# Feature tile of a DLRM interaction: slots outside, samples inside

**Trace summary.** One profiled execution on the slowest core, in us unless ns is written; L12 is line 12 of the kernel. 1 busy time (PEld: TensorE's weight loads), 2 busy tenths in 40 slices (PEclk: granted clock), 3 DMA queues, 4 the chain that ended last, 5 costly groups with the idle time before them and its releaser, 6 DMA issues.

```text
span 117.5 us, 3367 instructions
## 1 busy us (share of the span) xinstructions
PE 92.3 (78%) x1460; PEld 74.1 (63%) x1460; DVE 70.3 (60%) x104; ACT 52.9 (45%) x80; POOL 73.2 (62%) x76
## 2 busy tenths in 40 slices
PE   5918996971999696878950799879975899939992
PEld 2305874641778575666740799677965789839890
DVE  5239999909998999896309203926221964118222
ACT  4049859549689879944420030211510415400311
POOL 1777687777777778677767767777777771000000
PEclk9996899999589999999999559999999999985999
DMA  3799999998999999312212112112112111000000
GB/s 70 187 238 244 224 223 227 209 221 192 238 224 255 222 254 249 111 45 59 59 50 60 56 52 64 47 50 63 49 50 71 46 49 46 6 0 6 0 0 1
DMA packets 7318, 13.27 MB, mean 113 GB/s; under 512 B 2368, under 2 KB 3520, under 8 KB 7304
## 3 DMA queue, kind: packets, MB, share of 16 engines
q1 hardware_dynamic: 5000, 8.34, 31.9%
q0 software_dynamic: 2304, 4.72, 15.4%
HBM read 13.05 MB, written 0.00 MB: 111 GB/s over the span
## 4 chain that ended last, share of the span: by engine, by line
PE 37%; DMA 26%; DVE 21%; issue 8%; SPq 3%; ACT 2%; DVEq 0%
DMA want<-ids_lookup 26%; PE gram L353 12%; PE wide L386 7%; DVE hot L555 7%; PE ring L405 6%; DVE flipped L591 5%; DVE low L542 4%; PE ring L315 3%; PE wide L376 2%; PE ring L362 2%; PE wide L332 2%; PE wide L333 2%; DVE gram_rows L577 2%; DVE featT L626 2%; SPq L257 1%
## 5 line engine op out<-in xcount | busy, mean ns | idle before, releaser
L287 POOL DMA_INDIRECT rows<-tbl,idx x72 | 73.0, 1015 | 24.0 <-issue 21.4
L332 PE MATMUL wide<-hot,high 125*128 125x512 f32 x64 | 27.8, 435 | 9.6 <-DVE low L542 6.5
L555 DVE TENSOR_TENSOR hot<-want,rowid 125x512 fp32r<-125x512 int32 x48 | 30.6, 694 | 4.9 <-DMA want<-ids_lookup 4.9
L333 PE MATMUL wide<-hot,low 125*128 125x512 f32 x64 | 26.9, 421 | 0.0
L332 PEld LDWEIGHTS wide<-hot,high 125*128 125x128 f32 x64 | 13.0, 204 | 15.6 <-issue 11.6
L353 PE MATMUL gram<-featT 128*32 128x26 f32 x1024 | 13.6, 202 | 9.4 <-issue 4.9
L353 PEld LDWEIGHTS gram<-featT 128*32 128x32 f32 x1024 | 11.8, 118 | 11.7 <-issue 7.4
L577 DVE COPY gram_rows<-gram 128x416 f32<-128x416 f32 x4 | 2.4, 592 | 21.6 <-PE gram L353 21.6
L333 PEld LDWEIGHTS wide<-hot,low 125*128 125x128 f32 x64 | 13.2, 206 | 2.4
L450 ACT ACTIVATE high<-table 125x1024 fp32r<-125x1024 f32 (+1 forms) x9 | 8.6, 962 | 9.2 <-DMA table<-tbl 8.3
L626 DVE COPY featT<-ring 128x384 f32<-128x384 f32 (+1 forms) x11 | 10.3, 941 | 3.2 <-PE ring L315 3.2
(11 more groups left out here) (32 smaller groups left out, 55.5 us busy)
## 6 DMA issues: line engine op xcount, KB each, us to landing
table<-tbl SPq DMA_DIRECT2D x8, 448.0 KB
want<-ids_lookup SPq DMA_DIRECT2D x8, 256.0 KB, 7.5
rows<-tbl,idx POOLq DMA_INDIRECT x72, 6.8
wp<-w_pairs SPq DMA_DIRECT2D x3, 234.0 KB
w2s<-w SPq DMA_DIRECT2D x2, 256.0 KB, 8.8
wd<-w_dense SPq DMA_DIRECT2D x2, 256.0 KB, 8.7
table<-tbl SPq DMA_DIRECT2D x8, 52.0 KB
dense_rows<-dense SPq DMA_DIRECT2D x1, 256.0 KB, 8.8
```

Source lines behind the costliest of these rows:

```text
L287: pool.indirect_dma_start(rows[:, c % ROWBUFS, f, :], None, tables[GATHER[f]], bass.IndirectOffsetOnAxis(ap=idx[:, c, f:f + 1], axis=0),). ...
L332: nc.tensor.matmul(wide[q % 2][:], high[0:RP, q % 2, k, :], mov, start=(k == 0), stop=False)
L333: nc.tensor.matmul(wide[q % 2][:], low[0:RP, q % 2, k, :], mov, start=False, stop=(k == KL - 1)).then_inc(hot_used, 1)
L555: nc.vector.tensor_tensor(hot[0:RP, n % HOT, :], want[0:RP, q, :], rowid[0:RP, k:k + 1].to_broadcast([RP, B]), ALU.is_equal).then_inc(hot_ ...
```

**Old kernel.**

- median of 3 runs: 119.41 us (118.49 to 121.29)
- the profiled execution: 119.38 us, span 117.5 us
- busy: PE, weight loads, VectorE, ScalarE, GpSimd: 92.3, 74.1, 70.3, 52.9, 73.2 us
- Gram matmuls (L353), 1024 records: 13.6 us busy, 12% of the chain
- copies into `featT` on VectorE (L626), on ScalarE (L513, L482): 10.3 us, 9.6 us and 8.7 us
- mean granted TensorE clock: 0.927 of full

**Task.**

```python
e = jnp.stack([tbl_0[ids[:, 0]], ..., tbl_25[ids[:, 25]]], axis=1)      # (512, 26, 128)
sd = jnp.einsum('bfd,bd->bf', e, dense)
ss = jnp.einsum('bfd,bgd->bfg', e, e)
pairs = ss[:, iu, ju]                                                   # i < j: 325 a sample
h = jnp.concatenate([dense, sd, pairs, dense], axis=1)                  # (512, 607)
h = jnp.maximum(h @ W_top1 + b_top1, 0.0)                               # 607 -> 512
h = jnp.maximum(h @ W_top2 + b_top2, 0.0)                               # 512 -> 256
y = h @ W_top3                                                          # 256 -> 1
```

**Modification.** The tile's last two dimensions change places. A copy into a slot then writes a run of samples next to each other, and the two operands of a sample's Gram matmul are read with a step of 512 elements. Nothing else is changed: the same instructions in the same order, in the same number.

```diff
-        featT = sb("featT", [P, B, SLOTS])
+        featT = sb("featT", [P, SLOTS, B])
...
-                        last = nc.tensor.matmul(gram_block(n)[part, m, :], featT[:, b, :], featT[:, b, 1:1 + NJ],
+                        last = nc.tensor.matmul(gram_block(n)[part, m, :], featT[:, :, b], featT[:, 1:1 + NJ, b],
                                                 start=True, stop=True)
...
         def feat_slots(c, g):
-            return featT[:, c * P:(c + 1) * P, GROUP_AT[g]:GROUP_AT[g + 1]].rearrange("p b j -> p j b")
+            return featT[:, GROUP_AT[g]:GROUP_AT[g + 1], c * P:(c + 1) * P]
...
-                    nc.scalar.activation(featT[:, :, NG + q], wide[q % 2][:], ACT.Copy).then_inc(looked_up, 1)
+                    nc.scalar.activation(featT[:, NG + q, :], wide[q % 2][:], ACT.Copy).then_inc(looked_up, 1)
...
-                        nc.scalar.activation(featT[:, :, DENSE], bank[:], ACT.Copy)
+                        nc.scalar.activation(featT[:, DENSE, :], bank[:], ACT.Copy)
...
-            nc.vector.memset(featT[:, :, DENSE + 1:SLOTS], 0.0).then_inc(pads_zero, 1)
+            nc.vector.memset(featT[:, DENSE + 1:SLOTS, :], 0.0).then_inc(pads_zero, 1)
...
-                        nc.vector.tensor_copy(featT[:, :, DENSE], bank[:])
+                        nc.vector.tensor_copy(featT[:, DENSE, :], bank[:])
```

**Estimate beforehand.** From about 50 us to the end it took one chain through TensorE as the bound. Stepped reads +11 us, copies -1.4 and filled gaps -3 gave +6.6 us: 126 us, range 117.4 to 139.

**After the run.** Run time went up by 6.0%.

The changed kernel takes 126.32 us (median of 4 runs, 125.43 to 127.42) beside 120.1 us of the kernel before (4 runs): a ratio of 1.0595, 95% interval 1.0454 to 1.0736. It is slower, at the forecast 126 us. Beside the larger sets of runs of the kernel before that came with the experiments (medians 119.96 us of 19 and 120.38 us of 13) the change costs about 5%. The profiled execution took 126.26 us, its span is 124.4 us.

The account below looks back on a forecast made before the run.

Parts of the forecast that it names:

- The price of a stepped read: Gram weight loads and matmuls: VectorE's 0.74 ns more per element, a quarter counted: 10.7 ns a pair, 11 us over 1,024 pairs.
- both operands pay and their prices add up: Gram on TensorE: each weight load and matmul pair reads 32 + 26 = 58 stepped elements, 43 ns more before overlap.
- The gaps: TensorE's "issue" waits, 2.02 us amid the last Gram and two shorter ahead: slower reads partly fill them, 3 us taken back.
- copies there count for nothing: Feature-tile copies ahead of 50 us: the chain waits for index loads there, so shorter copies gain nothing.
- The four copies on the chain: Feature-tile copies that release Gram products after about 50 us, 3.7 us together: contiguous writes give back about 1.4 us.
- The stepped read hides behind a slow matmul, 117.6 us: Gram rival: its cost stays the same, leaving the copies' 1.4 us with a little slack; no separate chance given.
- The other rival: Gram rival: four column groups share one read path, so the Gram grows by more than twice as much; no separate chance given.

**Why the forecast time was met, and which steps of it were wrong.**

**The main cause.** The Gram's matmuls read both operands with a step of 2,048 bytes, and this takes them from 13.6 to 31.9 us busy. With every sample row made 16 bytes longer, so that the step is 2,064 bytes, the same kernel has 18.4 us there and takes 121.97 us (one execution); with 64 bytes it has 20.4 us and takes 121.23 us, 0.4% over the kernel before (interval of the ratio 0.9998 to 1.0089) instead of 5 to 6% over it. So of the 18.3 us that the Gram grew by, 13.5 us hang on the step's being 2,048 bytes and the remaining 4.8 us on its being a step. Why this step costs so much was not settled. The Gram's busy time rises with the largest power of two that divides the step: 18.4 us for 2,064 bytes (16), 20.4 us for 2,112 (64), 24.3 us for a step of 128 bytes in the old layout (128) and 31.9 us for 2,048. These are four points, one of them in another layout; whether other powers of two cost as much as 2,048 was not tried.

**How the time comes about**, from the two traces (span 117.5 to 124.4 us, +6.9 us):

| | before | after | difference |
|---|---|---|---|
| start of the first Gram | 55.96 us | 52.24 us | -3.7 us |
| the Gram's stretches, gaps within them not counted | 14.07 us | 31.87 us | +17.8 us |
| gaps within them (1.14 + 1.71 + 2.02 us) | 4.87 us | 0 | -4.9 us |
| all else behind the first Gram | 42.60 us | 40.29 us | -2.3 us |

**The price of a stepped read was too low.** The forecast took what a stepped element costs VectorE, 0.74 ns more, and let four column groups share it: 10.7 ns a record, 11 us in all. Measured in busy time it was (31.9 - 13.6) us / 1,024 = 17.9 ns. VectorE's price had been read at a step of 128 bytes, and at that step the Gram's records grew by (24.3 - 13.6) / 1,024 = 10.4 ns, beside the estimated 10.7 ns; with 2,064 bytes they grew by 4.7 ns. So what failed is carrying the price from one length of step to another. That it carried from VectorE's writes to TensorE's reads at 128 bytes may be chance, as nothing shows that four groups share it. That both operands pay and their prices add up was right: in the new layout, with the moving operand's 26 elements alone stepped the Gram took 20.6 us and with the stationary operand's 32 alone 25.5 us, which is 6.4 and 11.3 us over the 14.2 us with none, and together the 17.7 us of both. One rate for every element does not fit: 11.3 us is more than 32/58 of 17.7 us (9.8 us).

**The gaps filled more.** The forecast took back 3 us of the 4.9 us in which TensorE stood amid a Gram for nothing that the profile shows. All three gaps vanished. In the runs with other reads these gaps came to 3.6 us with the Gram 14.2 us busy, 2.4 us with 18.4 us and 0.2 us with 24.3 us, so a Gram that goes more slowly leaves less of them; what they are waits for is not shown.

**The new writes did count ahead of the first Gram.** The forecast said that before 50 us the chain waits for index loads and that copies there count for nothing. But the five kernels with contiguous writes and the Gram read in other ways, and the change itself, began their last lookup copy between 50.3 and 51.8 us, and the two with stepped writes (the kernel before, and it with its Gram read with a step of 128 bytes) at 53.9 and 54.65 us (one trace each). The traces show where these 3 us arise: at an index load. First the chain of the kernel before (start us, us, what), then the work of ScalarE that waited for the same load after the change, where it was issued at 16.31 us:

```profile
16.19 10.08 DMA want<-ids_lookup
```

```profile
23.29 1.34 ACT L460 ACTIVATE apart<-want,rowid 125x512 f32<-125x512 int32 x2 [0.36 <-DMA want<-ids_lookup]
```

So it was not issued sooner; it landed in 7.0 us instead of 10.1 us. With the old writes and the Gram read with a step of 128 bytes it took 9.3 us, with the new writes and the Gram read as runs 7.2 us. Whether the shorter copies (ScalarE's lookup copies are 8.7 us busy before and 4.7 us after) are what lets it land sooner is not shown.

**What the forecast did not see: the gathers are a second chain, of nearly the same length.** With the new writes kept and both Gram operands read as runs (products of the wrong elements, in the same number), the kernel took 120.64 us, 0.7% more than before, though its first Gram began 3.4 us earlier. GpSimd issued the gathers one after another, in the end every 1.25 us, until 97 us (96.3 to 98.5 us in all kernels); the last rows landed at 99.4 us, and 20 us of work followed. So no gain ahead of that point reached the end. TensorE stood idle for rows, after that the granted clock was 0.62 of full between 100 and 104 us, and eight matmuls that take 0.89 us at the full clock took 1.71 us; that the 0.7% comes from this is argued, not shown. In the changed kernel the slow Gram brought TensorE to the last chunk's remaining turns only at 103.1 us, without a wait for rows, against 98.45 us before. That is 4.6 us, and with the last Gram at 7.2 us instead of 4.7 us (its gap included) it makes 7.2 us; the passage between the two got 0.3 us shorter, and 6.9 us is what the span grew by.

**The time was met by luck: errors cancelled.** The Gram with its gaps came to +12.9 us instead of +8. Everything else came to -6.0 us (-3.7 and -2.3) instead of -1.4. The four copies on the chain were not the error: the passages of the chain in which they stood got 0.4, 0.2, 0.3 and 0.3 us shorter, about 1.3 us in all. (The forecast's own rate, for two copies of 512 and two of 384 elements, also gives 1.3 us and not 1.4.) Of the rest, 3.3 us lie ahead of the last lookup's copy, where the index load came sooner, and 1.5 us elsewhere behind the first Gram. These 1.5 us were not divided further, and they need not be the copies': with the old writes kept and the Gram read with a step of 128 bytes, all else behind the first Gram took 40.5 us too. The sum, +6.9 us, lay beside the +6.6 us forecast.

**The rivals.** "The stepped read hides behind a slow matmul, 117.6 us" did not occur at any step: even with 2,064 bytes the Gram grew by 4.8 us. And at a hidden price the time would not have been 117.6 us, since the gathers hold the end: with no step at all it was 120.64 us. The other rival, that the four groups share one read path and the Gram grows by more than twice the 11 us, did not come about either: it grew by 18.3 us. What the groups share was not tested.

**What to carry to other kernels.**

When a layout makes an engine read down a tile, look at the step in bytes before the number of elements: here 16 bytes more in each row took back 13.5 of the 18.3 us that the Gram's busy time had grown by. Before a gain on the chain is counted, look for the second chain that ends close behind it; here the landing of the last gathered rows, at 99.4 to 100.2 us, held up every version with the shorter copies and a faster Gram. A total that is met proves none of its terms: compare them one by one in the two traces.

**What the runs showed of the hardware that I had not expected.**

- TensorE's Gram, 1,024 records of 32 + 26 elements, was busy 14.2 us read as runs, 18.4 us with a step of 2,064 bytes, 20.4 us with 2,112, 24.3 us with 128, and 31.9 us with 2,048. The Trainium skill, SBUF — State Buffer, in its note on SBUF "cachelines" under "Door 1: The DMA port swizzle (why `[64,N]` ≈ `[32,N]`)", says that accesses within a 16-byte line go at full rate and that each access to a new line pays. The runs agree that a step pays; by that rule alone the four steps would pay alike, and the measurement, which has 4 to 18 us for them, decides.
- ScalarE's and VectorE's copies into the tile took 2.4 to 2.9 us beside a Gram read with 2,048 bytes, and 0.55 to 0.63 us beside one read with 2,112 bytes or as runs. The Trainium skill, SBUF — State Buffer, in "SBUF: two separate sides", says "PE, ACT, and DVE's dedicated pair never wait on anyone." Here two of these engines were slowed by what the third read, so the measurement decides again. It is not only copies into the tile that TensorE reads: ScalarE's copies of a Gram out to another tile took 2.95 and 1.26 us beside the next part of the Gram, against 0.52 us in the same places of the kernel before.
- At a granted clock of 0.50 (1.2 GHz; the stretch from 64.60 us in the changed kernel) 128 records took 3.97 us, and at 1.00 (2.4 GHz; the stretch from 52.24 us) 4.04 us: with this step the array's clock does not set the Gram's rate.
